# Value products of an attention kernel in two groups of eight heads a turn, in place of four groups of four

## The chip, the cores and the metric

The kernel runs on one core of a Trainium2 chip. The metric is the device time of one execution in microseconds (us), from one launch to its end; lower is better. Five engines of the core work side by side: TensorE (PE, with its weight loads shown apart as PEld), VectorE (DVE), ScalarE (ACT), GpSimd (POOL), and SyncE (SP), which here only issues DMA transfers.

## What is computed

Four steps act on an input of 32 batches, each of 256 tokens with 128 channels, in float32: an attention with rotary position embedding, a small feed-forward product, a second attention without rotary embedding and with ternary weights, and the same feed-forward product again. Each attention has 16 heads of 8 channels.

```python
x = x + attn_a(layernorm(x))     # 16 heads of 8 channels, rope on q and k
x = x + ffn(layernorm(x))        # one 128x128 product with a low-rank part folded in
x = x + attn_b(layernorm(x))     # 16 heads of 8 channels, no rope
x = x + ffn(layernorm(x))
...
scores = jnp.einsum('bhtd,bhsd->bhts', q, k) / scale
attn = jax.nn.softmax(scores, axis=-1)
out = jnp.einsum('bhts,bhsd->bhtd', attn, v)
```

## The kernel before

The work is cut into 64 turns. Turns 0 to 31 are the 32 batches through the first attention and feed-forward; turns 32 to 63 are the same batches through the second. A turn's program on each engine runs over 16 heads h = 0 to 15, and the stages of different batches lie in one turn: while the scores of batch c are made, the row maxima are made for batch c+2, the projections for batch c+5, and the output product for batch c-2. So the projections in a turn are of the first kind (with rope, six ScalarE instructions for q and k) up to turn 26, and of the second kind (no rope, four ScalarE instructions) from turn 27.

What TensorE does in a turn is written out in `step`. For each head h it issues, in this order:

- `key_major_scores`: two matmuls of the scores, keys on the partitions, into one of three banks of `ps_st` (line 677). ScalarE takes their exponential into `pt` (line 470). Called **st(h)** below. It waits until the exponential of the head that had the bank is done.
- one or two small products, at heads fixed by the table `PE_AT`: transposes at h=1, the q projection at 4, `mrow` at 5, the k projection at 8, the feed-forward product `z` at 9 (line 763), the output product `y` at 12 and 13 (line 749), the v projection at 15. They share two banks of `ps_small`; each waits until the reader of the bank's product before it is through (`small_bank_free`). `z` follows `q` in its bank, so it waits for `q_ok`, which ScalarE gives after the last of the instructions that read q. `y` at 12 follows `k` and waits for `k_ok`.
- `token_major_scores`: two matmuls of the scores of batch c+2, tokens on the partitions, into one of two banks of `ps_mx` (line 690). VectorE reduces each to its row maxima (line 587). Called **mx(h)** and **reduction(h)** below. mx(h) waits for reduction(h-2).
- after the head, where the table `QUADS_AT` says so, one group of value products, `times_v` (line 703): for four heads, eight float32 matmuls of 32 output columns, each shown as two instructions in the trace. Four heads lie side by side in the array's columns. The sum of groups 0 and 1 is one bank of `ps_pv`, that of groups 2 and 3 the other.

VectorE has between its 16 reductions a few short instructions, at the heads that `DVE_AT` fixes: statistics, `mxp` (lines 593 and 597, which feed `mrow`), a reciprocal at 12, `x1` at 14 (line 622 or 625), `x2` at 10. ScalarE has between its 16 exponentials the copies of the small products; after head 3 it copies `ps_pv` to `o_sb`. `mrow` also goes by a DMA of SP (line 305) into the operand `qs` of the next turn's st(0), after SP has issued the DMAs that precede it in its own order (`SP_ORDER`).

A list of turns is written out, and others are loops of four turns; the order inside a turn is the same.

Of the kernel before, what the change touches and what calls it, by code (L numbers as in the profile page):

```python
# [19 lines left out]
T, C, H, D = 256, 128, 16, 8  # L20
# [22 lines left out]
QK_OUT_AT = [{(0, 0): 4, (0, 1): 6, (0, 2): 7, (1, 0): 8, (1, 1): 9, (1, 2): 10},  # L43
             {(0, 0): 4, (0, 1): 6, (1, 0): 8, (1, 1): 10}]

QUADS_AT = {0: 6, 1: 10, 2: 14, 3: 18}
POOL_ORDER = ["x1b", "xb", "splits", "norm", "rstd", "rope"]
SP_ORDER = ["stacks", "sums", "parts", "rows", "reciprocals"]

# [28 lines left out]
def reach(eng, sem, n, per, off, extra=0):  # L78

    if per * (n.c + off) + extra > 0:  # L80
        eng.wait_ge(sem, n.lin(per, off, extra))
# [11 lines left out]
def steps(eng, body):  # L93

    for first, count, looped in SEGMENTS:
        if looped:
            with eng.Fori(0, count // UNROLL) as i:
                for u in range(UNROLL):
                    body(Step(first + u, i))
        else:  # L100
            for c in range(first, first + count):
                body(Step(c))
# [14 lines left out]
def build(nc, io, out):  # L117
# [4 lines left out]
    with ctx:  # L122
# [14 lines left out]
        for name, fields in PACKS.items():  # L137
            tile = sb(name, [128, sum(width for _, _, width in fields)])
            at = 0
# [510 lines left out]
        def _(pe):  # L650
# [3 lines left out]
            def setup():  # L654

                pe.wait_ge(consts_in, N_CONST)
                mm(ps_pv[0:4, 0, 0:128], lo_downT, aux_down, start=True, stop=True).then_inc(setup_pe, 1)
                pe.wait_ge(setup_dve, 1)
                mm(ps_pv[0:50, 0, 0:128], lo_upT, lo1[:, :], start=True, stop=True).then_inc(setup_pe, 1)
                pe.wait_ge(setup_dve, 2)  # L660
                mm(ps_pv[:, 0, 0:128], lo2[:, :], aux_upT, start=True, stop=True).then_inc(setup_pe, 1)
                pe.wait_ge(setup_dve, 3)
                pe.wait_ge(setup_pool, N_FIXED)
                for a in range(2):
                    mm(ps_pv[:, 0, a * 128:a * 128 + 128], bv_rep[:, a], woT[a], start=True, stop=True)
                mm(ps_pv[:, 1, 0:128], averages[:, :], wfT, start=True, stop=True).then_inc(setup_pe, 1)
                pe.wait_ge(setup_dve, SETUP_DVE)
                pe.wait_ge(fill_in, 16)

            def key_major_scores(n, h):  # L670

                if h == 0:
                    reach(pe, mrows_in, n, 16, 1)
                reach(pe, exp_ok, n, 16, 0, ST_BEFORE[h] + 1)
                r = n.ring(0, 4)
                for s in range(TT):
                    last = mm(ps_st[:, ST_BANK[h], s], ks[0:KALL, r, h, s * 128:s * 128 + 128],  # L677
                              qs[0:KALL, r, h, :], start=True, stop=True)
                last.then_inc(st_ps, 1)

            def token_major_scores(n, h):

                if h == 0 and n.c == -2:
                    pe.wait_ge(zeros_ok, 2)
                if h == 0:
                    reach(pe, stacks_in, n, STACKS, 3)
                r = n.ring(2, 4)
                reach(pe, mx_ok, n, 16, 2, h - 1)
                for i in range(TT):
                    last = mm(ps_mx[:, h % 2, i], qs[0:KMAX, r, h, i * 128:i * 128 + 128],  # L690
                              ks[0:KMAX, r, h, :], start=True, stop=True)
                last.then_inc(mx_ps, 1)

            def times_v(n, off, u):

                i, r = u % 2, u // 2
                reach(pe, exp_ok, n, 16, off, 4 * u + 4)
                if u == 0:
                    reach(pe, v_ok, n, 1, off + 1)
                    reach(pe, o_ok, n, 1, off)  # L700
                for s in range(TT):
                    for j in range(4):
                        last = mm(ps_pv[32 * j:32 * j + 32, r], vpad[:, n.ring(off, 4), s, i, r * 4 + j, :],  # L703
                                  pt[:, u, j, s], start=(i == 0 and s == 0), stop=(i == 1 and s == 1))
                last.then_inc(pv_ps, 1)
# [67 lines left out]
            def step(n):  # L773
                if n.c == SETUP_STEP:
                    setup()
                for h in range(H):
                    if n.has(0):
                        key_major_scores(n, h)
                    for name, pieces, at in small_at:
                        if h == at:  # L780
                            small_product(n, name, pieces)
                    if n.has(2):
                        token_major_scores(n, h)
                    for u, at in QUADS_AT.items():

                        if h == at % H and n.has(-(at // H)):
                            times_v(n, -(at // H), u)
            steps(pe, step)


# [60 lines left out]
```

## Time and profile before

| | |
|---|---|
| median of 3 runs | 1088.74 us (1085.45 to 1090.94) |
| the profiled execution | 1091.14 us |
| its span in the profile | 1089.3 us |
| TensorE busy | 93% of the span, 99% between 200 and 300 us |
| TensorE's granted clock, mean | 0.99 of full speed |
| VectorE busy | 81% of the span, 85% between 200 and 300 us |
| ScalarE busy | 78% of the span, 86% between 200 and 300 us |
| GpSimd busy | 61% of the span, 82% between 200 and 300 us |
| DMA engines busy | 55% between 200 and 300 us |

The profiled execution's own time lies 2.4 us above the median. A busy TensorE is not one at its peak: matmuls are pipelined, so two instructions that follow without a gap overlap in the profile, and the pitch from start to start tells more than a duration does. In the timeline "x2" or "x16" after a row says how many instructions of one kind were merged into it, and a bracket at the end tells how long the engine was idle before it and what ended that.

### The profile page before, as it was taken

The page shows a single profiled execution, that of the slowest core. Times are in us where ns is not written, and L with a number is a line of the kernel's source. Part 1 is how long each engine was busy: PE and PEld are TensorE (multiplying, and loading weights), DVE is VectorE, ACT ScalarE, POOL GpSimd, SP SyncE. Part 2 cuts the span into 40 slices and gives each one's busy share as a digit, 9 for nine tenths or more (in the row PEclk, how much of TensorE's full clock was granted, in tenths as well). Part 3 has the DMA queues.
Part 4 walks back from the last instruction along what each step waited for, and adds up shares of the span by engine and source line. Part 5 has one row for each costly group of instructions (what it writes and reads, how often), then busy time and mean ns, then how long its engine had stood idle before and what let it go on. Part 6 is the DMA issues. An engine that isn't in the chain of part 4 may idle for free.

```text
span 1089.3 us, 30959 instructions
## 1 busy us (share of the span) xinstructions
PE 1008.7 (93%) x9868; PEld 666.1 (61%) x9868; DVE 882.4 (81%) x1931; ACT 847.5 (78%) x1857; POOL 660.3 (61%) x812
## 2 busy tenths in 40 slices
PE   3189999999999999999999999999999999999994
PEld 1145666666666666666666666666666666666662
DVE  2488888888888888888888888888888888888832
ACT  3149888888888888888888888878888888787681
POOL 6586788778877887786445444553554454445223
PEclk9999999999999999999999999999999999999996
DMA  2263555555555555555565456555554555555311
GB/s 88 82 170 98 151 142 139 145 149 150 144 148 154 148 146 139 157 153 146 140 156 152 136 140 155 144 138 149 147 150 136 156 148 145 130 154 136 104 54 40
DMA packets 144013, 148.71 MB, mean 137 GB/s; under 512 B 25778, under 2 KB 126258, under 8 KB 134578
## 3 DMA queue, kind: packets, MB, share of 16 engines
q1 hardware_dynamic: 143930, 147.66, 50.9%
q8 instruction: 45, 0.74, 0.3%
q14 instruction: 38, 0.31, 0.1%
HBM read 110.92 MB, written 34.60 MB: 134 GB/s over the span
## 4 chain that ended last, share of the span: by engine, by line
PE 62%; DVE 15%; issue 8%; DMA 6%; SPq 4%; POOL 2%; ACT 1%; DVEq 0%; ACTq 0%; POOLq 0%
PE ps_pv L703 18%; PE ps_mx L690 15%; PE ps_st L677 15%; DVE mx L587 10%; PE ps_small L749 5%; DMA rs<-o_sb 4%; PE ps_small L763 3%; PE ps_small L755 2%; PE ps_small L734 2%; SPq L288 2%; DVE stat L553 1%; DVE mxp L597 1%; DMA qs<-mrow 1%; SPq L323 1%; PE ps_small L731 1%
## 5 line engine op out<-in xcount | busy, mean ns | idle before, releaser
L587 DVE TENSOR_REDUCE mx<-ps_mx 128x2 f32<-128x512 f32 x1024 | 687.1, 684 | 134.7 <-PE ps_mx L690 122.8
L470 ACT ACTIVATE pt<-ps_st 128x512 f32<-128x512 f32 x1024 | 593.2, 598 | 161.8 <-PE ps_st L677 155.5
L690 PE MATMUL ps_mx<-ks,qs 100*128 100x256 bf16 x2048 | 400.9, 278 | 19.2 <-DVE mx L587 10.5
L677 PE MATMUL ps_st<-qs,ks 102*128 102x256 bf16 x2048 | 393.1, 274 | 4.6 <-DMA qs<-mrow 3.7
L703 PE MATMUL ps_pv<-pt,vpad 128*32 128x256 f32 x4096 | 274.1, 385 | 0.8 <-ACT pt L470 0.5
L677 PEld LDWEIGHTS ps_st<-qs,ks 102*128 102x128 bf16 x2048 | 176.6, 97 | 134.6 <-issue 72.4
L690 PEld LDWEIGHTS ps_mx<-ks,qs 100*128 100x128 bf16 x2048 | 185.1, 99 | 101.9 <-DVE mx L587 66.3
L419 POOL TENSOR_TENSOR x1b<-x,pack_rows 128x256 f32<-128x256 f32 x64 | 46.7, 729 | 212.5 <-DVE x L622 175.0
L703 PEld LDWEIGHTS ps_pv<-pt,vpad 128*32 128x32 f32 x4096 | 107.0, 109 | 98.8 <-issue 39.3
L405 POOL TENSOR_TENSOR ctxn<-o_sb,rb 128x512 f32<-128x512 f32 x64 | 81.5, 1274 | 65.6 <-DMA rb<-rsum_dram 65.6
L749 PE MATMUL ps_small<-pack_second,ctxn 128*128 128x128 f32 x512 | 81.6, 283 | 9.7 <-POOL ctxn L405 9.5
L425 POOL TENSOR_TENSOR qk_cos<-qk_raw,pack_second 128x512 f32<-128x512 f32 x32 | 40.8, 1274 | 63.2 <-ACT qk_swap L460 63.2
L749 PEld LDWEIGHTS ps_small<-pack_second,ctxn 128*128 128x128 f32 x512 | 67.8, 193 | 17.1 <-issue 11.0
L381 POOL TENSOR_TENSOR part<-rest,part 128x512 bf16<-128x512 f32 x64 | 74.0, 1156 | 5.0
L507 ACT ACTIVATE xn<-xa,mr,rstd 128x128 f32<-128x128 f32 x128 | 62.7, 495 | 16.6 <-POOL mr L400 16.6
L378 POOL TENSOR_TENSOR part<-qk,part 128x512 bf16<-128x512 f32 x64 | 74.2, 1159 | 0.5
L379 POOL TENSOR_TENSOR rest<-qk,part 128x512 f32<-128x512 f32 x64 | 74.2, 1159 | 0.0
L394 POOL TENSOR_TENSOR rstd<-ve,half_neg 128x4 f32<-128x4 f32 (+1 forms) x73 | 68.7, 941 | 5.7
L460 ACT ACTIVATE qk_swap<-ps_small,pack_first 64x256 f32<-64x256 f32 x128 | 60.0, 469 | 3.0
L642 DVE SCALAR_TENSOR_TENSOR x<-ps_small,rstd,x1b 128x128 f32<-128x128 f32 x128 | 38.5, 343 | 28.9 <-POOL rstd L394 20.3
L720 PE MATMUL ps_small<-pack_first,xn 128*128 128x128 f32 x128 | 27.3, 296 | 36.9 <-ACT xn L507 36.0
L392 POOL TENSOR_TENSOR ve<-mv,eps 128x4 f32<-128x4 f32 (+1 forms) x73 | 14.6, 200 | 59.0 <-DVE mv L560 56.0
(71 smaller groups left out, 1056.6 us busy)
## 6 DMA issues: line engine op xcount, KB each, us to landing
qs<-q_dram SPq DMA_DIRECT2D x64, 576.0 KB
ks<-k_dram SPq DMA_DIRECT2D x192, 192.0 KB
rb<-rsum_dram SPq DMA_DIRECT2D x128, 128.0 KB
q_dram<-part SPq DMA_DIRECT2D x64, 192.0 KB
k_dram<-part SPq DMA_DIRECT2D x192, 64.0 KB
xa<-in_x SPq DMA_DIRECT2D x16, 256.0 KB, 2.8
xr<-in_x SPq DMA_DIRECT2D x16, 256.0 KB, 4.8
mid<-x SPq DMA_DIRECT2D x16, 256.0 KB, 6.5
```

Of the source, the lines that this page charges most:

```text
L378: nc.gpsimd.tensor_tensor(to[:, :, 1], now, to[:, :, 0], ALU.subtract)
L379: nc.gpsimd.tensor_tensor(rest[:, :, :], now, to[:, :, 0], ALU.subtract).then_inc(rest_ok, 1)
L381: nc.gpsimd.tensor_tensor(to[:, :, 2], rest[:, :, :], to[:, :, 1], ALU.subtract).then_inc(parts_ok, 1)
L394: nc.gpsimd.tensor_tensor(rstd[:, both], ve[:, both], half_neg[:, both], ALU.pow).then_inc(rstd_ok, 1)
L405: nc.gpsimd.tensor_tensor(ctxn[:, :, :], o_sb[:, n.ring(-2, 2)], rb[:, :, :], ALU.mult).then_inc(norm_ok, 1)
L470: nc.scalar.activation(pt[:, u, h % 4], ps_st[:, ST_BANK[h]], ACT.Exp, scale=float(D) ** -0.5).then_inc(exp_ok, 1)
L507: last = nc.scalar.activation(xn[:, i], xa[:, (n.c + 6) // 2 % 2, n.c % 2, i], ACT.Identity, scale=rstd[:, TT + i:TT + i + 1], bias=mr1[:, ...
L587: nc.vector.tensor_reduce(mx[:, n.ring(2, 2), :, h], ps_mx[:, h % 2], AX, ALU.max, negate=True).then_inc(mx_ok, 1)
L677: last = mm(ps_st[:, ST_BANK[h], s], ks[0:KALL, r, h, s * 128:s * 128 + 128], qs[0:KALL, r, h, :], start=True, stop=True)
L690: last = mm(ps_mx[:, h % 2, i], qs[0:KMAX, r, h, i * 128:i * 128 + 128], ks[0:KMAX, r, h, :], start=True, stop=True)
L703: last = mm(ps_pv[32 * j:32 * j + 32, r], vpad[:, n.ring(off, 4), s, i, r * 4 + j, :], pt[:, u, j, s], start=(i == 0 and s == 0), stop=(i ...
L749: last = mm(bank[:, i * C:i * C + C], ctxn[:, r, i * 128:i * 128 + 128], woP[a][r], start=(r == 0), stop=(r == 1))
```

## The change

The table that places four groups of value products after heads 6, 10, 14 and 2 of the next turn is replaced by one that places two, each of two of the old groups: groups 0 and 1 after head 10, groups 2 and 3 after head 2 of the next turn. Group 0 thus moves from head 6 to 10 and group 2 from head 14 to head 2 of the next turn. No instruction is added or taken away, and no other engine's program changes.

```diff
-QUADS_AT = {0: 6, 1: 10, 2: 14, 3: 18}
+OCTETS_AT = {0: 10, 1: 18}
...
-                    for u, at in QUADS_AT.items():
+                    for r, at in OCTETS_AT.items():
 
                         if h == at % H and n.has(-(at // H)):
-                            times_v(n, -(at // H), u)
+                            for i in range(2):
+                                times_v(n, -(at // H), 2 * r + i)
```

On TensorE, in a turn of the first kind, from head 6 to head 10, before the change (`ps_st` is st, `ps_mx` is mx, `ps_pv` the value products; L734 is the k projection and L763 is z):

```order
L703 MATMUL ps_pv<-pt,vpad 32x256 x8
L677 MATMUL ps_st<-qs,ks 128x256 x2
L690 MATMUL ps_mx<-ks,qs 128x256 x2
L677 MATMUL ps_st<-qs,ks 128x256 x2
L734 MATMUL ps_small<-xnT,pack_first 128x256
L690 MATMUL ps_mx<-ks,qs 128x256 x2
L677 MATMUL ps_st<-qs,ks 128x256 x2
L763 MATMUL ps_small<-pack_first,x1T 128x128 x2
L690 MATMUL ps_mx<-ks,qs 128x256 x2
L677 MATMUL ps_st<-qs,ks 128x256 x2
L690 MATMUL ps_mx<-ks,qs 128x256 x2
L703 MATMUL ps_pv<-pt,vpad 32x256 x8
```

And the same stretch with the change:

```order
L690 MATMUL ps_mx<-ks,qs 128x256 x2
L677 MATMUL ps_st<-qs,ks 128x256 x2
L690 MATMUL ps_mx<-ks,qs 128x256 x2
L677 MATMUL ps_st<-qs,ks 128x256 x2
L734 MATMUL ps_small<-xnT,pack_first 128x256
L690 MATMUL ps_mx<-ks,qs 128x256 x2
L677 MATMUL ps_st<-qs,ks 128x256 x2
L763 MATMUL ps_small<-pack_first,x1T 128x128 x2
L690 MATMUL ps_mx<-ks,qs 128x256 x2
L677 MATMUL ps_st<-qs,ks 128x256 x2
L690 MATMUL ps_mx<-ks,qs 128x256 x2
L703 MATMUL ps_pv<-pt,vpad 32x256 x16
```

The eight matmuls that stood ahead of z now stand behind it, with the eight of head 10.

On TensorE around head 14, before the change (L749 is y, L755 the v projection):

```order
L690 MATMUL ps_mx<-ks,qs 128x256 x2
L703 MATMUL ps_pv<-pt,vpad 32x256 x8
L677 MATMUL ps_st<-qs,ks 128x256 x2
L755 MATMUL ps_small<-pack_second,xnT 128x128 x2
L690 MATMUL ps_mx<-ks,qs 128x256 x2
```

With the change:

```order
L749 MATMUL ps_small<-pack_second,ctxn 128x128 x2
L690 MATMUL ps_mx<-ks,qs 128x256 x2
L677 MATMUL ps_st<-qs,ks 128x256 x2
L690 MATMUL ps_mx<-ks,qs 128x256 x2
L677 MATMUL ps_st<-qs,ks 128x256 x2
L755 MATMUL ps_small<-pack_second,xnT 128x128 x2
L690 MATMUL ps_mx<-ks,qs 128x256 x2
```

The group has left; v, the transposes of head 1 and st(0) of the next turn come sooner after head 13.

On TensorE around head 2 of the next turn, before (L741 is a transpose of head 1):

```order
L741 MATMUL ps_small<-pack_first,x1 128x128 x2
L690 MATMUL ps_mx<-ks,qs 128x256 x2
L677 MATMUL ps_st<-qs,ks 128x256 x2
L690 MATMUL ps_mx<-ks,qs 128x256 x2
L703 MATMUL ps_pv<-pt,vpad 32x256 x8
```

With the change:

```order
L741 MATMUL ps_small<-pack_first,x1 128x128 x2
L690 MATMUL ps_mx<-ks,qs 128x256 x2
L677 MATMUL ps_st<-qs,ks 128x256 x2
L690 MATMUL ps_mx<-ks,qs 128x256 x2
L703 MATMUL ps_pv<-pt,vpad 32x256 x16
```

The group there has doubled.

## Rows read from the trace of the kernel before

**Rows 1.** The page: busy us of each engine, share of the span, instructions

```profile
PE 1008.7 (93%) x9868; PEld 666.1 (61%) x9868; DVE 882.4 (81%) x1931; ACT 847.5 (78%) x1857; POOL 660.3 (61%) x812
```

**Rows 2.** The waits: us in total, times, longest us

```profile
PEld ps_mx L690 <- DVE mx L587: 66.3, 174, 1.1
```

**Rows 3.** The timeline of TensorE around one group: start, us, engine, instruction

```profile
408.13 0.39 PE L690 MATMUL ps_mx<-ks,qs 100*128 100x256 bf16 x2
408.45 1.07 PE L703 MATMUL ps_pv<-pt,vpad 128*32 128x256 f32 x16
409.45 0.39 PE L677 MATMUL ps_st<-qs,ks 102*128 102x256 bf16 x2
```

**Rows 4.** The timeline of a turn of the first kind, from st(3) to st(3)

```profile
405.85 0.39 PE L677 MATMUL ps_st<-qs,ks 102*128 102x256 bf16 x2
...
406.28 0.60 ACT L470 ACTIVATE pt<-ps_st 128x512 f32<-128x512 f32 x1 [0.87 <-PE ps_st L677]
...
410.53 0.47 ACT L460 ACTIVATE qk_swap<-ps_small,pack_first 64x256 f32<-64x256 f32 x1
...
411.05 0.52 PEld L763 LDWEIGHTS ps_small<-pack_first,x1T 128*128 128x128 f32 x4 [0.17 <-ACT qk_swap L460]
...
411.60 0.39 PE L690 MATMUL ps_mx<-ks,qs 100*128 100x256 bf16 x2
...
412.04 0.38 PE L690 MATMUL ps_mx<-ks,qs 100*128 100x256 bf16 x2
...
413.36 0.39 PE L677 MATMUL ps_st<-qs,ks 102*128 102x256 bf16 x2
...
421.27 0.39 PE L677 MATMUL ps_st<-qs,ks 102*128 102x256 bf16 x2
```

**Rows 5.** The timeline of a turn of the second kind, from st(3) to st(11)

```profile
592.31 0.39 PE L677 MATMUL ps_st<-qs,ks 102*128 102x256 bf16 x2
592.37 1.16 POOL L381 TENSOR_TENSOR part<-rest,part 128x512 bf16<-128x512 f32 x1
592.52 1.06 DVE L597 TENSOR_TENSOR mxp<-mx,mxp 128x32 bf16<-128x32 f32 x1
...
594.97 0.39 PE L690 MATMUL ps_mx<-ks,qs 100*128 100x256 bf16 x2
...
600.04 0.39 PE L677 MATMUL ps_st<-qs,ks 102*128 102x256 bf16 x2
```

**Rows 6.** The same turn, from st(11) to st(3)

```profile
602.46 1.29 DVE L587 TENSOR_REDUCE mx<-ps_mx 128x2 f32<-128x512 f32 x2
...
603.67 0.41 DVE L625 TENSOR_TENSOR x<-ps_small,xb 128x256 f32<-128x256 f32 x1
...
604.96 0.69 DVE L587 TENSOR_REDUCE mx<-ps_mx 128x2 f32<-128x512 f32 x1 [0.88 <-PE ps_mx L690]
...
605.77 0.68 DVE L587 TENSOR_REDUCE mx<-ps_mx 128x2 f32<-128x512 f32 x1
...
606.51 0.39 PE L690 MATMUL ps_mx<-ks,qs 100*128 100x256 bf16 x2
...
607.83 0.39 PE L677 MATMUL ps_st<-qs,ks 102*128 102x256 bf16 x2
```

**Rows 7.** The timeline of turns of the second kind: mrow's DMA, and st(0) behind one

```profile
601.03 0.69 SPq L305 DMA_DIRECT2D qs<-mrow  x1
...
604.70 0.38 PE L677 MATMUL ps_st<-qs,ks 102*128 102x256 bf16 x2
...
696.17 0.71 SPq L305 DMA_DIRECT2D qs<-mrow  x1
...
698.73 0.11 PEld L677 LDWEIGHTS ps_st<-qs,ks 102*128 102x128 bf16 x2 [0.55 <-DMA qs<-mrow]
```

**Rows 8.** All st matmuls of 24 turns from turn 3, and of the next 33: count, first and last start

```profile
L677 PE MATMUL ps_st<-qs,ks x768: 270/272/283, 125.8 to 497.2; 102*128 102x256 bf16 x192
...
L677 PE MATMUL ps_st<-qs,ks x1056: 270/272/283, 498.9 to 1015.0; 102*128 102x256 bf16 x176
```

## The prediction

> **What bounds the kernel now.** I read the page first. TensorE is busy 93% of the span, VectorE 81% and ScalarE 78% [rows 1], so TensorE looks like the bound. The list of waits corrects that: TensorE's weight loads stand 66.3 us, in 174 pieces, for VectorE's reductions [rows 2]. The timeline then shows the turn as a lock between three engines. A first-kind turn takes 421.27 - 405.85 = 15.42 us from st(3) to st(3) [rows 4], a second-kind turn 607.83 - 592.31 = 15.52 [rows 5, 6]. The two kinds must be walked apart, because different engines release TensorE in them. They weigh about the same: 24 regular turns of the first kind lie between 125.8 and 498.9 us, 15.55 each, and 33 of the second from there to about 1016.8, 15.70 each [rows 8]; what these means have over 15.42 and 15.52 are turns with an extra wait.
>
> **What a group costs.** Around one group the starts are mx at 408.13, value products at 408.45, st at 409.45 [rows 3]. A pair of score matmuls takes (412.04 - 411.60) / 2 = 0.22 from start to start, since that step holds an mx pair and an st pair [rows 4]. So the group takes 1.32 - 0.22 = 1.10. The 16 instructions run as four rounds of four side by side. Four rounds fill 1.07 us from first start to last end; with an instruction's duration of about 0.4 (the last round's own) taken off, three steps are 0.67, or 0.22 each. Four steps are then about 0.87 and the edges of the group 0.23. Joining two groups should save one pair of edges, 0.23, and a merged group takes 1.97. Two merges a turn over 64 turns: 0.46 x 64 = 29 us, if TensorE alone set the time.
>
> The Trainium skill, "TensorEngine Tiling (Array Packing)", section Key Properties, says that changing the tiling mode drains TensorE. That is a reason for these edges; by that rule alone the change gives the full 29 us.
>
> **First kind, st(3) to st(11).** z starts 411.05 - 405.85 = 5.20 after st(3), and its weight load stood 0.17 for ScalarE's qk_swap, the last reader of q, which began at 410.53 and took 0.47 [rows 4]. ScalarE itself has been at work without a pause since the exponential of head 3 at 406.28, which st(3) releases 0.43 after its start. Nothing of that chain moves: the order on ScalarE is the same and its start hangs on st(3). TensorE, freed of the group of head 6 (1.10), comes to z at 5.20 - 0.17 - 1.10 = 3.93, plus, as an estimate, 0.4 that it loses to VectorE when heads 6 and 7 close up; 4.3 to 4.4. There it must stand until 5.20 all the same, 0.8 to 0.9 us. From z to st(11) the old turn takes 413.36 - 411.05 = 2.31 with one group in it. The new one has four rounds more in it, 0.87. So this half-turn goes from 7.51 to 8.38: **0.87 worse**. What covered the ScalarE chain was the group that is now behind z.
>
> **Second half of the turn, both kinds.** Without the group of head 14, VectorE's chain paces TensorE. In the old turn reduction 13 starts at 602.46, that is 2.42 after st(11) at 600.04; two reductions take 1.21 (to x1 at 603.67); reduction 15 then waits 0.88 for mx(15), delayed by the group, until 604.96 [rows 5, 6]. Without the group mx(15) comes 1.10 sooner, so that reduction 15 follows x1: 3.63 + 0.3 to 0.4 = 3.95 after st(11) instead of 4.92. Reduction 0 comes 605.77 - 604.96 = 0.81 later (a reduction of 0.60 and a statistics instruction), mx(2) 606.51 - 605.77 = 0.74 behind that, at 5.50 instead of 6.47. From mx(2) to st(3) the old turn takes 607.83 - 606.51 = 1.32, the new one 2.19. So st(3) comes at 7.69, against 7.79 in the second kind and 421.27 - 413.36 = 7.91 in the first: **0.10 and 0.22 better**.
>
> **Second kind, st(3) to st(11).** q has fewer ScalarE instructions here and z doesn't wait. The row to see is mxp at 592.52: it took 1.06 and ended at 593.58 together with a GpSimd instruction of 1.16 that began at 592.37 [rows 5]. It held reduction 3 back by about 0.5, and so mx(6), at 594.97 or 2.66 after st(3), where the first kind has 408.13 - 405.85 = 2.28 [rows 3 to 5]. After a merged group VectorE stands idle for 0.9 us or so before mx(3) comes, and mxp falls into that idle time. Then VectorE's chain sets the half-turn: reduction 3 starts about 0.65 after st(3) (a pair's 0.22 and the 0.4 that an mx lasts [rows 5]), five reductions of 0.60 with some 0.8 of small instructions lead to reduction 8 at 4.45, mx(10) follows 0.74 later at 5.2, and st(11) after 2.19 at 7.4 to 7.5, against 7.73 now: **0.25 to 0.3 better**; I take 0.28.
>
> **The DMA that comes nearer.** st(0) now stands 604.70 - 592.31 = 12.39 after st(3), mrow's DMA is issued at 8.72 in turns with a load and store in SP's queue before it (every second turn), and one that was waited for took 698.73 - 696.17 = 2.56 from issue to use [rows 5, 7]. With the group of head 14 gone, st(0) could start at about 11.0, and the data are there at 11.3. VectorE is some 0.4 behind at that point, so that a delay of 0.3 is mostly hidden; I add 0.1 to 0.2 in 16 turns, 2 us. In the first kind st(0) comes at about 12 and nothing waits. SP issues mrow's DMA behind those of the split parts, and behind it the reciprocals' go, so a late mrow makes no other DMA later.
>
> **The sum.** First kind: +0.87 - 0.22 = +0.65 in 24 turns, 15.6; a few of these turns are above 15.42 by mxp's wait, which goes: -2.5. Together +13. Second kind: -0.10 - 0.28 = -0.38 in 33 turns, -12.5, and +2 for the DMA; the extra waits of its irregular turns (33 x 0.18 = 6 us) stay, and grow by 2 as SP has less slack in a shorter turn: -8.5. The first three turns have no z and the last ones no VectorE chain: -1. The sum is +3.5 on the profiled execution's 1091.14, so 1094.6; that execution lies 2.4 above the median of the runs, 1088.74, and against this the forecast is 1088.7 + 3.5 = **1092**.
>
> **Unknown sizes.** The step into the second half of a merged group may cost nothing or up to the 0.23 of the edges; I take nothing, because both halves have the same tiles. If 0.23, the second kind gains little and the sum rises by 15, to 1107 at the most. z's stand could be less than 0.87 only if ScalarE's chain got shorter, and it has no idle time to give.
>
> **Rivals.**
> - *TensorE is the bound and the edges go* (chance 0.07): 29 us less, 1060. For it speak 93% busy and the edges; against it the 66 us of waits for VectorE, and z's wait.
> - *Second kind gains more than first loses* (0.15): if TensorE's time between the groups, not VectorE's chain, paced the second kind, it would gain 0.46 x 33 = 15 us, and the irregular turns' extra waits would partly be hidden by the earlier mrow's product: 13 - 15 - 8 = -10, 1079.
> - *mrow's DMA takes the place of the wait* (0.35), on the other side: in every second turn of the second kind st(0) stands for qs. If issue or landing is later by 0.4 than in the rows (9.1, or 3.0), VectorE's backlog no longer covers it; each turn's wait then also delays the issue in the next. It decides from a landing at 11.4 after st(3). At 0.8 us in 16 turns it costs 13 and the second kind's gain is gone: +13 to +15, 1103.
> - *The forecast*, where one kind's loss and the other's gain nearly cancel (0.43), with its own range 1085 to 1098.
>
> **How the numbers follow.** A measurement of this kernel tells about 0.5% (5.4 us) from no change. Faster by more than that holds the first two rivals, 0.22; within it lies most of the forecast, 0.41; slower holds the third rival and the forecast's upper edge, 0.37. The range of 1076 to 1105 leaves out the first rival and the far ends.
>
> **What would show it.** In a first-kind turn of the changed kernel: st(3) to st(11) 8.4 us, with a wait of 0.8 or more at z's weight load for qk_swap, and st(11) to st(3) 7.7. In a second-kind turn 7.45 and 7.7, with mxp beside a GpSimd instruction but no late reduction 3, and VectorE idle about 1 us after each merged group. A merged group of 32 instructions spans 1.9 to 2.0. The first half of the span gets longer, the second shorter. It would be wrong if z's wait in the first kind did not grow, or if st(0) stood for qs in most of the second-kind turns.

## The result, and the profile after

The changed kernel takes 1099.51 us (median of 4 runs, 1097.64 to 1103.1), against 1088.76 for the kernel before beside it: a ratio of 1.0105, with an interval of 1.0067 to 1.0143. That is 1% slower, where 1092 was forecast. The profiled execution took 1103.1 us with a span of 1101.3, so 12.0 above the one of before, at the same granted clock (0.99). These 12.0 us are what the comparison of the two traces has to place.

The page after, busy us of each engine, answers to [rows 1]:

```profile
PE 996.6 (90%) x9868; PEld 674.1 (61%) x9868; DVE 866.6 (79%) x1931; ACT 832.2 (76%) x1857; POOL 660.0 (60%) x812
```

TensorE has 12 us less to do and the kernel takes 12 us more. TensorE's own work got shorter, and that is not what sets the time. The waits say where the time stands (engine, line, releaser; us in total, times, longest); the first answers to [rows 2]:

```profile
PEld ps_mx L690 <- DVE mx L587: 111.4, 282, 1.3
...
PEld ps_small L763 <- ACT qk_swap L460: 19.1, 24, 0.8
...
PEld ps_st L677 <- DMA qs<-mrow: 8.1, 10, 1.6
```

The wait for VectorE went from 66.3 to 111.4 us, and a wait that took 2.6 us in all before is now 0.79 us in each of 24 turns: z's weight load for the last reader of q. The same in the timeline of a first-kind turn (turn 17), from st(3) to st(11) and st(3), as [rows 4]:

```profile
351.12 0.39 PE L677 MATMUL ps_st<-qs,ks 102*128 102x256 bf16 x2
...
351.55 0.60 ACT L470 ACTIVATE pt<-ps_st 128x512 f32<-128x512 f32 x1 [1.89 <-PE ps_st L677]
...
355.80 0.47 ACT L460 ACTIVATE qk_swap<-ps_small,pack_first 64x256 f32<-64x256 f32 x1
...
356.31 0.52 PEld L763 LDWEIGHTS ps_small<-pack_first,x1T 128*128 128x128 f32 x4 [0.79 <-ACT qk_swap L460]
...
357.62 1.93 PE L703 MATMUL ps_pv<-pt,vpad 128*32 128x256 f32 x32
...
359.48 0.39 PE L677 MATMUL ps_st<-qs,ks 102*128 102x256 bf16 x2
...
367.16 0.39 PE L677 MATMUL ps_st<-qs,ks 102*128 102x256 bf16 x2
```

z starts 5.19 us after st(3), as before (5.20): ScalarE's chain sets that moment, and it didn't move. The two halves are 8.36 and 7.68, so 16.04 for the turn in place of 15.42. The value products span 1.93 us; from the start of the mx before them, at 357.29, to st(11) it is 2.19.

A turn of the second kind (turn 41) answers to [rows 5, 6]:

```profile
731.26 0.94 DVE L597 TENSOR_TENSOR mxp<-mx,mxp 128x32 bf16<-128x32 f32 x1
...
731.98 0.39 PE L677 MATMUL ps_st<-qs,ks 102*128 102x256 bf16 x2
...
732.63 0.69 DVE L587 TENSOR_REDUCE mx<-ps_mx 128x2 f32<-128x512 f32 x1 [0.42 <-PE ps_mx L690]
...
735.04 0.11 PEld L690 LDWEIGHTS ps_mx<-ks,qs 100*128 100x128 bf16 x2 [0.46 <-DVE mx L587]
...
736.05 0.11 PEld L690 LDWEIGHTS ps_mx<-ks,qs 100*128 100x128 bf16 x2 [0.36 <-DVE mx L587]
...
736.07 2.60 DVE L587 TENSOR_REDUCE mx<-ps_mx 128x2 f32<-128x512 f32 x4
...
737.39 0.38 PE L690 MATMUL ps_mx<-ks,qs 100*128 100x256 bf16 x2
...
737.70 1.93 PE L703 MATMUL ps_pv<-pt,vpad 128*32 128x256 f32 x32
...
739.57 0.39 PE L677 MATMUL ps_st<-qs,ks 102*128 102x256 bf16 x2
...
747.31 0.39 PE L677 MATMUL ps_st<-qs,ks 102*128 102x256 bf16 x2
```

mxp lies beside the merged group, VectorE then stands idle for 0.42 us before reduction 3, and the halves are 7.59 and 7.74. That is 15.33 for the turn, against 15.52. The two waits for VectorE in it, 0.46 and 0.36, are those of mx(7) and mx(8).

Where st(0) stands for mrow's DMA, one case of each kind, as in [rows 7]:

```profile
533.49 0.69 SPq L305 DMA_DIRECT2D qs<-mrow  x1
...
539.56 0.39 PE L677 MATMUL ps_st<-qs,ks 102*128 102x256 bf16 x2 [0.58 <-DMA qs<-mrow]
...
615.63 0.69 SPq L305 DMA_DIRECT2D qs<-mrow  x1
...
618.90 0.11 PEld L677 LDWEIGHTS ps_st<-qs,ks 102*128 102x128 bf16 x2 [1.60 <-DMA qs<-mrow]
```

The one was used 6.1 us after its issue, the other 3.3. But mrow's DMA is not the only one that is waited for in these turns. In turn 30, whose second half takes 9.06 us where 7.74 is the rule, st(0) doesn't stand for it at all; VectorE's reciprocal stands for the row sums, and then mx(15) for VectorE:

```profile
560.24 1.65 SPq L323 DMA_DIRECT2D rs<-o_sb  x2
...
569.83 0.35 DVE L613 RECIPROCAL rinv<-rs 128x32 f32<-128x32 f32 x1 [1.38 <-DMA rs<-o_sb]
...
570.78 0.11 PEld L690 LDWEIGHTS ps_mx<-ks,qs 100*128 100x128 bf16 x2 [1.26 <-DVE mx L587]
```

Last, the st matmuls of the same 24 and 33 turns, as in [rows 8]; the 33 end at 1028.0:

```profile
L677 PE MATMUL ps_st<-qs,ks x768: 270/272/283, 126.5 to 509.0; 102*128 102x256 bf16 x192
...
L677 PE MATMUL ps_st<-qs,ks x1056: 270/272/421, 511.6 to 1024.5; 102*128 102x256 bf16 x176
```

Read from st(3) to st(3), the stretches compare so:

| stretch | before | after | difference | forecast |
|---|---|---|---|---|
| to turn 3 | 125.8 | 126.5 | +0.7 | ends together -1 |
| 24 turns, first kind | 373.2 | 385.1 | +12.0 | +13 |
| 33 turns, second kind | 517.8 | 516.5 | -1.4 | -8.5 |
| the rest | 72.6 | 73.3 | +0.7 | (in the -1) |
| span | 1089.3 | 1101.3 | +12.0 | +3.5 |

The bounds of the stretches, to the hundredth, are 125.76, 498.92 and 1016.76 before and 126.46, 511.58 and 1028.03 after; each entry is rounded by itself.

### The profile page after: what moved, and what is told of

Same layout as the page of the kernel before. It is cut to its first block, busy times and chain, and to the rows that moved or that the text cites. A ratio compares the mean times of both kernels' runs of the same rounds, so it can differ in the third digit from the quotient of the medians.

```text
span 1101.3 us, 30968 instructions
## 1 busy us (share of the span) xinstructions
PE 996.6 (90%) x9868; PEld 674.1 (61%) x9868; DVE 866.6 (79%) x1931; ACT 832.2 (76%) x1857; POOL 660.0 (60%) x812
## 4 chain that ended last, share of the span: by engine, by line
PE 43%; issue 14%; DVE 13%; ACT 10%; DMA 9%; SPq 7%; POOL 2%; DVEq 1%; ACTq 0%; POOLq 0%
PE ps_pv L703 18%; PE ps_mx L690 10%; PE ps_st L677 8%; DVE mx L587 8%; ACT pt L470 4%; DMA qs<-mrow 4%; SPq L288 4%; DMA rs<-o_sb 3%; PE ps_small L763 3%; PE ps_small L749 2%; ACT qk_swap L460 2%; ACT o_sb L486 2%; SPq L323 2%; DVE rinv L613 1%; DMA out<-x 1%
## 5 line engine op out<-in xcount | busy, mean ns | idle before, releaser
L470 ACT ACTIVATE pt<-ps_st 128x512 f32<-128x512 f32 x1024 | 579.8, 595 | 191.1 <-PE ps_st L677 189.0
L690 PEld LDWEIGHTS ps_mx<-ks,qs 100*128 100x128 bf16 x2048 | 169.4, 99 | 143.6 <-DVE mx L587 111.4
L703 PE MATMUL ps_pv<-pt,vpad 128*32 128x256 f32 x4096 | 249.4, 384 | 0.0
L677 PEld LDWEIGHTS ps_st<-qs,ks 102*128 102x128 bf16 x2048 | 186.1, 97 | 95.6 <-issue 53.2
L703 PEld LDWEIGHTS ps_pv<-pt,vpad 128*32 128x32 f32 x4096 | 120.5, 110 | 94.6 <-issue 26.9
L749 PE MATMUL ps_small<-pack_second,ctxn 128*128 128x128 f32 x512 | 78.7, 277 | 7.4 <-POOL ctxn L405 7.4
L749 PEld LDWEIGHTS ps_small<-pack_second,ctxn 128*128 128x128 f32 x512 | 67.6, 193 | 9.7 <-issue 7.8
L763 PE MATMUL ps_small<-pack_first,x1T 128*128 128x128 f32 x256 | 43.1, 292 | 13.5 <-ACT qk_swap L460 12.3
```

Source lines behind the costliest of these rows:

```text
L470: nc.scalar.activation(pt[:, u, h % 4], ps_st[:, ST_BANK[h]], ACT.Exp, scale=float(D) ** -0.5).then_inc(exp_ok, 1)
L749: last = mm(bank[:, i * C:i * C + C], ctxn[:, r, i * 128:i * 128 + 128], woP[a][r], start=(r == 0), stop=(r == 1))
L763: last = mm(bank[:, i * C:i * C + C], x1T[:, i * 128:i * 128 + 128], wfT, start=True, stop=True)
```

## The experiments

The theory in two parts: in the first kind, group 0 was the cover of ScalarE's chain ahead of z; elsewhere VectorE's chain paces the turn, so that a shorter TensorE gains little. The rival for the missing gain: mrow's DMA. Below, "the change" is the changed kernel, 1.0105 of the kernel before; runs on different chips are compared by such ratios.

### One join at a time

Group 0 moved to head 10, groups 2 and 3 left where they were (**group0_only**), and the opposite (**group2_only**):

```diff
-OCTETS_AT = {0: 10, 1: 18}
+QUADS_AT = {0: 10, 1: 10, 2: 14, 3: 18}     # group0_only
+QUADS_AT = {0: 6, 1: 10, 2: 18, 3: 18}      # group2_only
```

> Only the first pair is merged: group 0 moves from head 6 to head 10, group 2 stays at head 14. If the loss comes from z's wait for ScalarE, which group 0 no longer covers, then a first-kind turn has st(3) to st(11) of 8.4 us as in the changed kernel, and is about 16.1 us long: 24 x 0.65 = 16 us more. In the second kind mxp beside GpSimd stays in the way of reduction 3 and VectorE's chain then also has to wait out a doubled group: 0.3 us a turn, 10 us more. Together about 1110 us. If the loss comes from mrow's DMA instead, this kernel, whose st(0) stands as late as before, is at most as slow as before, 1080 to 1090.

Measured: 1109.02 us against 1088.28, ratio 1.0195 (1.0175 to 1.0215). Its waits:

```profile
PEld ps_mx L690 <- DVE mx L587: 115.7, 299, 0.9
...
PEld ps_small L763 <- ACT qk_swap L460: 18.0, 24, 0.8
```

No wait for mrow's DMA is left in it, and it is still slower than the change: so the loss doesn't need that DMA. Its 24 turns take 386.7 us, and its 33 take 521.3. There the first half is 8.04 on average in place of 7.77, the 0.3 that was expected, but the second half is 7.76 in place of 7.92, so that the 33 turns lose 3.5 us and not 10.

> Only the second pair is merged: group 2 moves from head 14 to head 2, group 0 stays ahead of z. If z's uncovered wait is what the first kind loses, a first-kind turn is now 7.5 + 7.8 = 15.3 us, 3 to 5 us less in all than before. A second-kind turn is 7.35 + 7.74 = 15.1 where nothing waits for mrow's DMA, 33 x 0.45 = 15 us less; with the waits for that DMA seen in the changed kernel (about 10 us) 5 us less. Together about 1079 us, faster than before. The rival, that long groups starve VectorE wherever they stand, would have half of the changed kernel's loss here: about 1094.

Measured: 1081.72 us, ratio 0.9943 (0.992 to 0.9966). Its waits:

```profile
PEld ps_mx L690 <- DVE mx L587: 55.2, 149, 0.9
PE ps_st L677 <- DMA qs<-mrow: 11.8, 18, 1.5
...
PEld ps_small L763 <- ACT qk_swap L460: 2.7, 16, 0.2
```

The first part of the theory holds: z's wait comes with group 0's move alone, 24 times up to 0.8, and the half-turn from st(3) to st(11) is 8.37 with it and 7.50 without. The second kind shows something that the forecast didn't have. With group 2 joined alone a regular turn takes 7.35 + 7.74 = 15.09; with group 0 joined too, the first half is 7.59. Group 0 at head 6 gave VectorE 1.1 us in which to catch up. When heads 6 to 8 close up TensorE waits for it at mx(7) and mx(8), which it doesn't in group2_only: a net loss of 0.24 where the join alone would save 0.23, so these waits cost some 0.47. Joining group 0 costs in both kinds, and joining group 2 pays. **group2_again**, the same kernel on another chip:

> Group 2 alone moved, as it was, on the chip of this call, so that the two orders of SP are compared with it there: 0.994 of the kernel before, as it measured.

Measured: 1090.79 us against 1090.85 there, ratio 0.9991 (0.9966 to 1.0017). Its regular turns are the same (7.35 in the first half), but

```profile
PE ps_st L677 <- DMA qs<-mrow: 24.0, 32, 1.5
```

stands where the other chip had 11.8 in 18. First-kind turns have some of it: 24 of them take 377.7 us, and 371.9 on the other chip. The expected 0.994 did not come; the gain of the join is in the regular turns of both, and here the waits for DMAs take it back.

### z one head later

```diff
-PE_AT = {..., "k": 8, "z": 9, ...}
+PE_AT = {..., "k": 8, "z": 10, ...}
```

> The changed kernel with z moved from head 9 to head 10. TensorE then does mx(9) and st(10) before it comes to z, so it stands there from about 4.9 instead of 4.4 after st(3), until the same 5.2; behind z only mx(10) and the merged group are left. By the theory that the first kind loses what TensorE stands at z for ScalarE, st(3) to st(11) falls from 8.37 to about 7.93, 24 x 0.44 = 10 us: about 1089. By the rival that long groups starve VectorE and z is a bystander, the time stays at 1099.

Measured: 1104.01 us against 1094.44 (another chip), ratio 1.0064 (1.0028 to 1.01). The timeline of a first-kind turn, st(3), z, the merged group and st(11):

```profile
363.13 0.39 PE L677 MATMUL ps_st<-qs,ks 102*128 102x256 bf16 x2
...
368.32 0.52 PEld L763 LDWEIGHTS ps_small<-pack_first,x1T 128*128 128x128 f32 x4
369.19 1.45 PEld L703 LDWEIGHTS ps_pv<-pt,vpad 128*32 128x32 f32 x32 [0.21 <-issue]
...
371.06 0.39 PE L677 MATMUL ps_st<-qs,ks 102*128 102x256 bf16 x2
```

z no longer waits, since one more head stands ahead of it, and the half-turn is 7.93: the 0.44 of that pair of score matmuls comes off 8.37, as expected, and in all 24 turns. They take 382.7 us together all the same, against 385.1, and not 10 less. Their second half, 7.68 throughout in the change, is 8.02 on average: in some of these turns the reciprocal or st(0) stands for its DMA, and the one from st(3) of turn 25 to the next has a second half of 11.04. This chip's kernel before is slower too, 1094.44, and the change was not profiled on it, so whether the shorter turn or the chip brought these waits stays open. In the second kind the first half grew from 7.59 to 7.87: at head 9 z lay inside a wait for VectorE and cost little, at head 10 it adds to the walk. A small product is cheap where TensorE waits anyway.

### The merged group two heads sooner

```diff
-OCTETS_AT = {0: 10, 1: 18}
+OCTETS_AT = {0: 8, 1: 18}
```

> The changed kernel with the first merged group after head 8, ahead of z, instead of after head 10. The group covers ScalarE's work on q again, so z should not wait in the first kind and st(3) to st(11) should be about 7.5. But st(9) to mx(10) now lie close together behind it, VectorE starts late on heads 9 and 10 and carries about 0.5 us of that into the next half-turn: 7.5 + 8.2 in the first kind (16.05 now), 7.5 + 8.2 in the second (15.3 now). Together -8 and +11: about 1102, with z's wait gone and VectorE's wait grown. If only z's wait mattered it would be 1079.

Measured: 1121.18 us against 1094.44, ratio 1.0242 (1.0184 to 1.0301). The timeline of a first-kind turn whose st(3) is at 370.10:

```profile
374.50 1.93 PE L703 MATMUL ps_pv<-pt,vpad 128*32 128x256 f32 x32
...
376.49 0.53 PEld L763 LDWEIGHTS ps_small<-pack_first,x1T 128*128 128x128 f32 x4
...
377.47 1.29 DVE L587 TENSOR_REDUCE mx<-ps_mx 128x2 f32<-128x512 f32 x2 [2.02 <-PE ps_mx L690]
...
386.23 0.39 PE L677 MATMUL ps_st<-qs,ks 102*128 102x256 bf16 x2
```

z's wait is gone and the first half takes 7.60, yet the turn takes 16.13. VectorE stood idle 2.02 us beside group and z, and what it lost there paces the other half: 8.52 in place of 7.68 (and 8.2 in the second kind). Here ScalarE's cover is bought with VectorE's time, and costs more than it saves. The per-turn numbers were those expected to 0.3; the ratio is 1.0242 where 1102 meant 1.012, the larger part of it the 0.4 us that each of the 24 turns has above the forecast.

### mrow's DMA elsewhere in SP's order

If the DMA is late because SP issues it behind the split parts, it should help to issue it first (**changed_rows_first**, and **before_rows_first** on the kernel before):

```diff
-SP_ORDER = ["stacks", "sums", "parts", "rows", "reciprocals"]
+SP_ORDER = ["stacks", "sums", "rows", "parts", "reciprocals"]
```

> The changed kernel with SP issuing mrow's DMA (and the x load that goes with it) ahead of the split parts' four DMAs instead of behind them, so at about 3.4 us after st(3) instead of 8 to 9.5. If the waits of st(0) in second-kind turns are for mrow's DMA by its place in SP's queue, they go, all second-kind turns are 15.3 us, and the kernel takes about 1089 us, 10 less than the changed one. If the queue as a whole is late (stacks, sums), nothing moves: 1099.

Measured: 1109.66 us against 1088.28, ratio 1.0214 (1.0183 to 1.0246). Its waits hold no row for mrow's DMA any more, and these:

```profile
POOL ctxn L405 <- DMA rb<-rsum_dram: 71.4, 45, 5.1
...
DVE rinv L613 <- DMA rs<-o_sb: 17.2, 19, 2.5
```

> The same move of mrow's DMA in the kernel before. There only a few turns wait for it, 33 x 0.18 = 6 us in all above the regular 15.52. By the theory of the DMA about 1085 us (4 less); by the rival that the queue as a whole is late, 1089.

Measured: 1104.28 us, ratio 1.0133 (1.0086 to 1.0179):

```profile
POOL ctxn L405 <- DMA rb<-rsum_dram: 109.1, 62, 4.7
...
DVE rinv L613 <- DMA rs<-o_sb: 56.9, 48, 3.3
```

Both expectations fell, with their rivals: both kernels got slower. The wait for mrow goes, and the reciprocal now stands for the row sums' DMA: 56.9 us in the second kernel, 13.2 before. The prediction's "a late mrow makes no other DMA later" speaks of the old order alone; mrow's DMA sooner makes others later.

The next idea was to leave SP's order and let ScalarE issue the DMA in second-kind turns (**changed_mrow_dma_by_act**, **group2_mrow_dma_by_act**):

```diff
-                    if n.has(1):
+                    if n.has(1) and not n.second(5):
...
+                    if h == ACT_AT["mrow"] + 1 and n.has(1) and n.second(5):
+                        reach(act, mrow_ok, n, 1, 2)
+                        nc.scalar.dma_start(qs[KMAX:KALL, n.ring(1, 4)], mrow[:, n.ring(1, 2)]).then_inc(mrows_in, 16)
```

> The changed kernel with mrow's DMA of second-kind turns issued by ScalarE after head 6, instead of by SP behind the four DMAs of the split parts; nothing else in SP's order moves. It is then under way about 3.6 us after st(3) and in at about 6.5, where st(0) wants it at 11.1. If the waits of st(0) come from this DMA's place in SP's queue, all second-kind turns are 15.3 us long: 33 x 15.33 = 506 against 516, about 1089. If the DMA queues as a whole set the turn, the wait goes elsewhere (reciprocals, stacks) and the time stays near 1099.

Measured: 1106.3 us against 1094.44, ratio 1.012 (1.0055 to 1.0185), no different from the change itself: the rival's outcome. st(0)'s matmuls stand 1.4 us for mrow, 6.6 in the change, and the 33 second halves are 7.89 on average in place of 8.06. But the first halves grew, from 7.59 to 7.72 in most turns. Issuing the DMA keeps ScalarE's queue for 0.62 us, and in such a turn ScalarE stands idle 0.29 before its next instruction, the last reader of q, which ends 4.49 after st(3) instead of 4.08. z, which waits for it, starts right behind, and mx(9) follows 0.12 later than in the change. So the 33 turns take 514.6 us, only 1.9 less, and the stretch behind them 3.0 more. The reciprocal of head 12 still waits, 8.1 us in all (6.6 in the change), the longest time here:

```profile
664.43 0.35 DVE L616 RECIPROCAL rinv<-rs 128x32 f32<-128x32 f32 x1 [2.21 <-DMA rs<-o_sb]
```

> Group 2 alone moved (the version that was faster than before), and mrow's DMA of second-kind turns issued by ScalarE. Its second-kind turns took 505 us with waits at st(0); without them 33 x 15.09 = 498. About 1075, if the queue's place is the cause, else 1082.

Measured: 1098.9 us, ratio 1.0032 (1.0001 to 1.0064), where 1075 or 1082 had been expected, with these waits:

```profile
DVE rinv L616 <- DMA rs<-o_sb: 20.7, 22, 2.1
...
PEld ps_st L680 <- DMA qs<-mrow: 3.6, 4, 1.8
```

Of the 11.8 us that st(0)'s matmuls stood for mrow in group2_only 2.6 are left, and the reciprocal's 3.2 have become 20.7. Part of that can be the chip: in group2_again, on yet another one, the reciprocal stood 9.6 us with mrow's DMA where it was. So the row sums' DMA was put first, ahead of the stacks (the big transfers from q_dram and k_dram into the operands, 576 KB and three times 192 by the profile, more than the 768 KB of the expectation) that seemed to hold it up:

```diff
-SP_ORDER = ["stacks", "sums", "parts", "rows", "reciprocals"]
+SP_ORDER = ["sums", "stacks", "rows", "parts", "reciprocals"]      # changed_sums_first, group2_sums_first
+SP_ORDER = ["sums", "rows", "stacks", "parts", "reciprocals"]      # group2_sums_rows_first
```

> The changed kernel with SP's order sums, stacks, rows, parts, reciprocals. The small DMA of the row sums (rs from o_sb) then goes out before the 768 KB of the stacks, and mrow's before the split parts. The theory: with shorter turns the stacks' DMAs spill into the next turn, the row sums behind them land late, the reciprocal waits, and so the stacks of that turn are later still; the turn is set by this loop. If so, both waits (st(0) for qs, the reciprocal for rs) go and every second-kind turn is 15.3: about 1089 to 1091 on a chip where the kernel before takes 1089. The rival is that the DMA engines' whole load is the limit, in whatever order: then 1099 or more, with the wait at another place (mx(0) for the stacks, or ctxn for rb). The first kind stays at 16.05.

Measured: 1133.73 us against 1090.85, ratio 1.0393 (1.0354 to 1.0432):

```profile
POOL ctxn L405 <- DMA rb<-rsum_dram: 161.5, 64, 7.3
...
PE ps_st L677 <- DMA qs<-mrow: 45.0, 48, 2.2
```

> Group 2 alone moved, with SP's order sums, stacks, rows, parts, reciprocals. By the loop theory second-kind turns are 15.1 throughout, 498 us for 33 of them against 505: about 1074 where the kernel before takes 1089. By the rival of the whole DMA load 1082 or more.

Measured: 1137.7 us, ratio 1.0443 (1.0388 to 1.0498). SP's queue in one turn, with the stacks (L335 and L339) just ahead of mrow's DMA:

```profile
701.57 0.81 SPq L335 DMA_DIRECT2D qs<-q_dram  x1
702.43 1.69 SPq L339 DMA_DIRECT2D ks<-k_dram  x3
704.39 0.71 SPq L305 DMA_DIRECT2D qs<-mrow  x1
```

and the chain that ended last, there:

```profile
704.39 6.28 DMA qs<-mrow
...
710.78 0.39 PE ps_st L677 x2
```

> As the one before, but with mrow's DMA ahead of the stacks too: order sums, rows, stacks, parts, reciprocals. The x loads of 256 KB come with it and stand ahead of the stacks. If what counts is only that the row sums go before the large transfers, it is like the one before, 1074. If the stacks are then late for mx(0) of the next turn, it is slower, 1085, with mx(0) waiting.

Measured: 1279.16 us (1250.76 to 1283.26) against 1090.85, at a granted clock of 0.92 to 0.94 where the others have 0.97 to 0.99. Even its shortest execution is 15% slower. Its waits:

```profile
POOL ctxn L405 <- DMA rb<-rsum_dram: 228.1, 64, 7.7
PE ps_mx L690 <- DMA ks<-k_dram: 153.8, 62, 4.8
```

All three expectations of a gain fell, though the third had named the wait of mx(0). The reciprocal has no wait for its DMA in any of the three, so its wait did hang on what SP had issued ahead of it. But SP first stands for the row sums, and the stacks start later: at a median of 3.0 us after st(3), against 1.8 us ahead of it in group2_only. mrow's transfer issued right behind them is in use only 6.3 us after its issue, and where the stacks go behind mrow and the loads of x, mx(0) itself stands for them. With that the theory that one place in SP's order makes the DMA waits is at an end: in each of the orders tried the wait moved to other transfers, and none gained.

## Why the prediction was off

The measured 1099.51 lies inside the stated 1076 to 1105, but above the 1085 to 1098 in which the forecast had its own range, and the profiled execution lost 12.0 us where 3.5 were summed up. Term by term:

- **The cost of a group.** Right. 1.93 us from the first start to the last end of a merged group, 0.86 more than [rows 3] show for one; nothing is lost between its halves. From start to start it takes 2.19 - 0.22 = 1.97, where two apart take 2.20. TensorE's busy time fell by 12.1 us. The Trainium skill, "TensorEngine Tiling (Array Packing)", section Key Properties, says that a change of tiling mode drains TensorE; the trace agrees that a join saves an edge of 0.23, and the full 29 us of its rival did not come, as TensorE was not what set the time.
- **First kind.** Right in mechanism and size: z's wait 0.79 (0.8 to 0.9), halves of 8.37 (8.38) and 7.68 (7.69), +12.0 in 24 turns (+13). group0_only, group2_only and changed_z_at_10 show the cause.
- **Second kind, the regular turn.** Here it failed. The step was "five reductions of 0.60 with some 0.8 of small instructions lead to reduction 8 at 4.45". In the trace reduction 3 starts at 0.65 as forecast, and reduction 8 at 4.66: the statistics instructions and gaps between the five take 1.0. mx(10) is then at 5.41 (5.2) and st(11) at 7.59 (7.45). The second half is 7.74 (7.69). A turn gains 0.19 and not 0.38; over 33 turns that is 6.3 of the 8.5 us by which the sum missed. group2_only puts it in other words: without the join of group 0 the half is 7.35, so that group 2's join gains 0.38 there and group 0's takes 0.24 back.
- **mxp.** Right: it moved beside the merged group, into idle time of VectorE. About 1 us of idle time was named; mxp takes 0.94 of it and 0.42 is left. It ends with the GpSimd instruction beside it: at 732.20, where that one, begun at 731.00 and 1.16 long, ends at 732.16. Its 64 durations run from 0.18 to 1.20. The Trainium skill, "SBUF — State Buffer", section Who interferes with whom, says that VectorE with two SBUF inputs contends with a GpSimd instruction that reads SBUF, for ports that are an exclusive lock, and that the order of issue decides who waits; the trace agrees, in the first kind too, where mxp begins at 366.52 and takes 0.51, the GpSimd instruction of 1.16 beside it having begun at 365.82. Of the 64, 62 begin inside a GpSimd instruction and end 0.05 to 0.09 us behind it.
- **DMA in the second kind.** Near in the sum, +4.9 (10.6 us above 33 regular turns, 5.7 before) against +4, and that is luck, for the mechanism was another. First, most of it is not mrow alone: in turns 28, 30, 38, 44 and 59 the reciprocal stood 0.9 to 1.4 us for the row sums, and their second halves hold 8.0 of the 10.6; st(0) stood for mrow behind it in three of them, and in turns 30 and 38 not at all. The prediction had no term for the row sums. Second, the landing of 2.56 stood for all turns. Of the 13 turns in which st(0) stood for mrow, the ten that had it issued 7.9 us or more after st(3) used it 2.4 to 3.7 us after its issue, and the three that had it issued at 6.3 to 7.5 used it 5.2 to 6.1 after. All of these come to 11.4 to 12.8 after st(3), while TensorE comes to st(0) at 11.1 in a turn without waits. In the turns that waited, an earlier issue bought no earlier landing; in the turns where it was issued at 5.4 to 6.0 nothing shows when it was in, only that st(0) didn't wait for it.
- **The ends.** -1 was forecast, +1.4 came. No run took that apart.
- **The rivals.** TensorE as the bound fell by its own busy time. The second kind gaining more than the first loses did not come; only in group2_only, with group 0 left at head 6, does the second kind gain much (517.8 to 505.2 us). The waits for mrow and the row sums took 4.9 us of the 6.3 that the regular turns of the second kind gained. The third rival named 1103 with 13 us for mrow's DMA, and the measured time is nearer to it than to 1092; but not by its mechanism, as the mis-sized walk of VectorE made most of the difference.

What stays open is what sets the moment at which mrow, row sums and stacks land, and why one chip has twice the waits of another in the same kernel. Whether the load on the DMA engines as a whole is the cause was argued and not tested: no run sends less data. No version here is shown to beat the kernel before: group2_only is 0.6% ahead on one chip and level on another.

## What to carry to other kernels

A block of work that looks like a cost on the busiest engine may be the cover of another engine's chain, and the place where a third catches up: before moving it, list who works beside it and walk each engine's chain from a fixed point, small instructions included. Here joining blocks to save their edges paid where the engine behind has its slack on the far side of the join (group 2), and cost where the block split a run of waits (group 0). When a DMA wait vanishes after a change in the issue order, look for it under another name before counting the gain.

## What was not expected of the hardware

Where st(0) stood for it, the same 16 KB transfer into `qs` was in use 2.4 us after its issue at best, 5.2 to 6.1 in other turns of the same kernel, and 6.3 behind the stacks. The Trainium skill, "DMA: Bandwidth & Descriptors", section Anatomy of one DMA — SWDGE (gpsimd) path, gives about 2.0 us as the fixed cost of a transfer that GpSimd issues; this one is issued by SyncE, and its shortest, 2.4, lies near that. The 8 KB row sums, issued right behind the stacks, were in use 7.8 to 9.1 us after their issue in the eight turns of the changed kernel that stood for them, and no turn stood for them in the three runs in which they went ahead of the stacks. That the rest is what was under way ahead on the same DMA engines is the likely reading, shown only for these cases behind the stacks. And reordering DMA issues alone, with the same transfers and the same bytes, slowed the kernel before by 1.3% (before_rows_first), put group 2's join 4.4% behind the kernel before on a chip where it is level with it in the old order (group2_sums_first, group2_again), and at least 15% behind with mrow's DMA ahead of the stacks too: more than the change itself.
